# A message-passing network on one Trainium2 core: two stage boundaries taken out, and one wait moved into the stage behind it

**Trace summary.** The page is one execution under the profiler, slowest core; times in us unless marked ns, Lnnn a source line. Parts: engine busy times, 40 slices in busy tenths (PEclk is TensorE's granted clock), DMA queues, the critical chain, the costliest instruction groups (busy, mean ns, idle before and its releaser), DMA issues. The chain is left out here.

```text
span 3494.1 us, 49028 instructions
## 1 busy us (share of the span) xinstructions
PE 2924.1 (84%) x15083; PEld 2135.4 (61%) x15109; DVE 2045.6 (59%) x4851; ACT 1156.3 (33%) x2529; POOL 2036.5 (58%) x2061
## 2 busy tenths in 40 slices
PE   4878878896899999439994996999749979899688
PEld 3666666785555555229992664555639955457577
DVE  7666666974788888899995445100254444214432
ACT  4555552332222222339992221000123311104210
POOL 5777774876777777675555774677567722000064
PEclk9999999998999999759997998999869989999889
DMA  6555553102899988826654233654042254436253
GB/s 196 181 185 184 186 187 121 47 1 67 237 268 264 264 261 258 302 99 199 199 164 146 82 129 121 206 155 131 6 159 66 69 192 159 151 99 207 97 172 107
DMA packets 286321, 552.64 MB, mean 158 GB/s; under 512 B 63009, under 2 KB 181734, under 8 KB 285558
## 3 DMA queue, kind: packets, MB, share of 16 engines
q1 hardware_dynamic: 203238, 390.67, 33.6%
q0 software_dynamic: 82832, 158.84, 16.2%
HBM read 375.63 MB, written 174.69 MB: 157 GB/s over the span
## 5 line engine op out<-in xcount | busy, mean ns | idle before, releaser
L162 POOL DMA_INDIRECT edge_weights<-shares,share_cell x416 | 459.3, 1104 | 223.0 <-PE bank L1575 119.3
L153 POOL DMA_INDIRECT edge_counts<-repeats,count_cell x416 | 412.1, 991 | 144.6 <-issue 116.5
L535 POOL DMA_INDIRECT layer_gnn_sum_rows<-xn_rows,src_cols x416 | 414.5, 996 | 126.6 <-issue 112.0
L1249 POOL DMA_INDIRECT layer_gnn_s_rows<-gat_rows,src_cols x416 | 399.1, 959 | 149.2 <-issue 116.4
L1297 PE MATMUL bank<-layer_gnn_h_nodes,layer_gnn_s_onehot_t 128*128 x1664 | 483.4, 413 | 0.9 <-DVE layer_gnn_s_onehot_t L1318 0.2
L599 PE MATMUL bank<-layer_gnn_sum_onehot,layer_gnn_sum_rows 128*128 128x256 f32 x832 | 269.2, 406 | 94.2 <-DMA layer_gnn_sum_rows<-xn_rows,src_cols 85.0
L1297 PEld LDWEIGHTS bank<-layer_gnn_h_nodes,layer_gnn_s_onehot_t 128*128 128x128 f32 x1664 | 282.8, 189 | 79.4 <-issue 3.8
L1307 ACT ACTIVATE layer_gnn_s_enc<-bank 128x256 f32<-128x256 f32 x416 | 159.4, 383 | 412.7 <-PE bank L1290 406.0
L2867 PE MATMUL bank<-layer_gnn_b_weights,xn_nodes 128*128 128x391 f32 x768 | 254.7, 493 | 33.0 <-DMA layer_gnn_b_weights<-edge_weights 33.0
L1574 PE MATMUL bank<-layer_gnn_w_onehot,layer_gnn_w_part 128*128 128x256 f32 x832 | 250.8, 384 | 12.8 <-DVE layer_gnn_w_part L1619 12.2
L736 DVE TENSOR_TENSOR edge_sums_turned<-edge_sums_turned,bank 128x512 f32 x208 | 143.0, 687 | 158.8 <-PE bank L600 155.7
(11 more groups left out here) (651 smaller groups left out, 6136.0 us busy)
## 6 DMA issues: line engine op xcount, KB each, us to landing
kept_rows<-layer_gnn_s_rows SPq DMA_DIRECT2D x104, 512.0 KB, 4.2
layer_gnn_w_rows<-kept_rows SPq DMA_DIRECT2D x104, 512.0 KB, 4.3
edge_weights<-layer_gnn_sum_zeros SPq DMA_DIRECT2D x108, 400.0 KB
layer_gnn_b_weights<-edge_weights SPq DMA_DIRECT2D x54, 782.0 KB, 4.5
layer_gnn_gcn_sum_counts<-edge_counts SPq DMA_DIRECT2D x50, 836.0 KB, 4.5
layer_gnn_s_dst_across<-in_dst_row SPq DMA_DIRECT2D x104, 256.0 KB
edge_counts<-layer_gnn_no_edges SPq DMA_DIRECT2D x25, 836.0 KB, 8.4
layer_ffn_e_w<-in_l1f_w SPq DMA_DIRECT2D x16, 1024.0 KB
```

The costliest lines, as they stand in the source:

```text
L153: nc.gpsimd.indirect_dma_start(g.counts, bass.IndirectOffsetOnAxis(ap=g.cell[:, sent(t):sent(t) + 1].bitcast(U32), axis=0), g.repeats[:, s ...
L162: nc.gpsimd.indirect_dma_start(g.weights, bass.IndirectOffsetOnAxis(ap=g.share_cell[:, sent(t):sent(t) + 1].bitcast(U32), axis=0), g.share ...
L535: nc.gpsimd.indirect_dma_start(rows[:, t % U, :], None, table, bass.IndirectOffsetOnAxis(ap=g.srcc[:, t:t + 1].bitcast(U32), axis=0)).then ...
L1249: nc.gpsimd.indirect_dma_start(rows[:, t % U, :], None, htable, bass.IndirectOffsetOnAxis(ap=g.srcc[:, t:t + 1].bitcast(U32), axis=0)).the ...
```

**Starting point.**

| what | value |
|---|---|
| runs of the kernel, median (lowest to highest) | 3500.55 us (3499.79 to 3503.44) |
| the profiled execution's own time | 3495.86 us |
| its span, first to last instruction | 3494.1 us |
| PE busy, share of the span | 2924.1 us, 84% |
| DVE, POOL, ACT busy | 2045.6, 2036.5, 1156.3 us |

**Task.**

```
# layer 1, FFN: one expert per node, weighted by its probability
idx = argmax(probs); y_tok = ybuf[idx, pos] * (prb * kept); y = nan_to_num(y_tok)
x = x + y
# layer 2, graph step: weighted sum over edges, and two products
h = x @ weight_l;  agg = segment_sum(edge_val * h[edge_col], edge_row)
x = x + agg + bias_l + x @ weight_r + bias_r         # on the normed x
# layer 3, FFN: H shared by all experts, one second layer per expert
H = gelu(x @ W1 + b1);  assign = argmax(softmax(H @ Wg + bg))
x = x + probs[assign] * (H @ Wd[assign] + bd[assign])
```

**Change tried.** It has three parts, one at each of the three places.

1. `collect_rows` goes. In the first expert FFN the SP queue itself waits for the 32 stores (both semaphores), then issues the 7 loads; the DVE queue adds the pieces at its end. It is all in the stage `experts`.
2. `layer2_sums` goes as a stage. Its queues' code stands behind that of `weighted_products` in the same stage. In place of the barrier the first turned tiles wait for the banks they overwrite (`lifted`), and POOL places counts 97 to 336 in one row.
3. In the gate of layer 3 the ring of rows has two slots, and they lie in the last piece of `wd`. SP's waits for the stores leave the gate and stand on SP in the routing stage (`meanwhile`). Behind them the last piece of `wd` is loaded, with a wait for it. The gate loads the other 7 pieces and the biases.

```diff
-def route(nc, g, name, logits, picks, capacity, slots, r, src, table, place=None):
+def route(nc, g, name, logits, picks, capacity, slots, r, src, table, place=None, meanwhile=None):
...
         @block.sync
         def _(sp):
+            if meanwhile is not None:
+                meanwhile(sp)
             if table is None:
                 return
...
-def collect_rows(nc, g, name, r, picks, held, out=None):
...
@@ layer1_ffn: experts, sync
+                for s in range(2):
+                    sp.wait_ge(stored[s], 16 * NR * (E // 2))
+                for (lo, hi), piece in zip(pieces, back_in):
+                    sp.dma_start(g.acc[:, lo:hi, :], r.back[lo * P:hi * P, :].rearrange("(t p) d -> p t d", p=P)).then_inc(piece, 16)
@@ experts, vector
+                for (lo, hi), piece in zip(pieces, back_in):
+                    dve.wait_ge(piece, 16)
+                    nc.vector.tensor_tensor(g.x[:, lo:hi, :], g.x[:, lo:hi, :], g.acc[:, lo:hi, :], ALU.add).then_inc(collected, 1)
+                dve.wait_ge(collected, len(pieces))
...
-        collect_rows(nc, g, "sw", r, 1, [g.acc])
@@ layer3_ffn: gate
-                RING, HALVES = 3, 2 * ST
...
-                rows_out = gb("rows_out", [P, RING, H3])
...
-                experts += [(bd, across(a.l3f_bd))]
+                rows_out = wd[:, NF - 1, :].rearrange("p (k h) -> p k h", k=RING)
...
+                experts = of_experts[0:NF - 1] + [(bd, across(a.l3f_bd))]
...
-                    for k in range(RING):
-                        sp.wait_ge(rows_stored[k], 16 * ((ST - 1 - k) // RING + 1))
                     sp.wait_ge(experts_in, 16 * len(experts))
                     sp.wait_ge(nodes_stored, 16)
...
-            route(nc, g, "top_route", logits, 1, None, None, r, None, None)
+            def last_of_experts(sp):
+                for k in range(RING):
+                    sp.wait_ge(rows_stored[k], 16 * ((ST - 1 - k) // RING + 1))
+                sp.dma_start(*of_experts[NF - 1]).then_inc(last_in, 16)
+                sp.wait_ge(last_in, 16)
+
+            route(nc, g, "top_route", logits, 1, None, None, r, None, None, meanwhile=last_of_experts)
@@ weighted_products: gpsimd
-            place_counts(nc, g, pool, COUNTED[0], COUNTED[1])
+            place_counts(nc, g, pool, COUNTED[0], COUNTED[2])
@@ weighted_products: tensor, behind the products
+            def turn(t):
+                if t >= 4:
+                    pe.wait_ge(placed, t - 3)
+                else:
+                    pe.wait_ge(lifted, 8 + t + 1)
...
+            pe.wait_ge(held, 16 * len(pairs))
+            for t in range(AHEAD):
+                turn(t)
+            for t in range(ST):
+                if t + AHEAD < ST:
+                    turn(t + AHEAD)
+                if t >= 4:
+                    pe.wait_ge(added, t - 3)
+                else:
+                    pe.wait_ge(lifted, 8 + 4 + t + 1)
...
-def layer2_sums(nc, g, wl, wr):
...
-        @block.gpsimd
-        def _(pool):
-            place_counts(nc, g, pool, COUNTED[1], COUNTED[2])
...
-        weighted_products(nc, g, a, table, bias, pairs)
-        layer2_sums(nc, g, wl, wr)
+        weighted_products(nc, g, a, table, bias, pairs, wl, wr)
```

More of the change, by code:

```diff
@@ L2117, in layer1_ffn @@
             rows, xt, ht, y = sb2("rows", [P, 2, NR, D]), sb2("xt", [P, 2, SLOTS]), sb2("ht", [P, NF, SLOTS]), sb2("y", [P, 2, NR, D])
+            pieces = [(lo, min(lo + 4, NT)) for lo in range(0, NT, 4)]
+            back_in, collected = [sem(f"back_in{c}") for c in range(len(pieces))], sem("collected")
             block = s2.enter_context(nc.Block(g.tag + "experts"))
@@ L2793, in vector, with weighted_products @@
                                     ALU.subtract, ALU.mult).then_inc(self.by_dve, 1)
-def weighted_products(nc, g, a, table, bias, pairs):
+def weighted_products(nc, g, a, table, bias, pairs, wl, wr):
     S, w = 6, -(-NODES // 8)
@@ L2807, in weighted_products @@
             "rows_stored", "listed", "fetched", "used", "done", "lifted", "numbered", "biased", "held"))
+        turned, placed, product, added, stat, aggr = (sem(n) for n in ("turned", "placed", "product", "added", "stat", "aggr"))
+        xnt = sb("xnt", [P, 4, 2, P])
+        AHEAD = 3
         norm = StepNorm(nc, g, "l2_norm", stack, (0, 4, LN_FIRST, NT))
@@ L2870, in _ @@
                 last.then_inc(used, 1)
+            def turn(t):
[3 more added lines that the diff above has]
+                    pe.wait_ge(lifted, 8 + t + 1)
+                for c in range(2):
+                    last = nc.tensor.transpose(g.ps[t % 4][:, c * P:(c + 1) * P], g.xn[:, t, c * P:(c + 1) * P], g.ident[:, :])
+                last.then_inc(turned, 1)
+            pe.wait_ge(held, 16 * len(pairs))
[8 more added lines that the diff above has]
+                    pe.wait_ge(lifted, 8 + 4 + t + 1)
+                bank = g.ps[4 + t % 4][:, 0:D]
+                for c in range(2):
+                    nc.tensor.matmul(bank, g.acct[:, c, t * P:(t + 1) * P], wl[:, c, :], start=(c == 0), stop=False)
+                pe.wait_ge(placed, t + 1)
+                for c in range(2):
+                    last = nc.tensor.matmul(bank, xnt[:, t % 4, c, :], wr[:, c, :], start=False, stop=(c == 1))
+                last.then_inc(product, 1)
         @block.scalar
@@ L2882, in _ @@
                     nc.scalar.activation(g.acct[:, b // 4, at:at + w], g.ps[b][:, 0:w], ACT.Copy).then_inc(lifted, 1)
+            for t in range(ST):
+                act.wait_ge(turned, t + 1)
+                if t >= 4:
+                    act.wait_ge(product, t - 3)
+                nc.scalar.activation(xnt[:, t % 4, :, :], g.ps[t % 4][:, 0:D].rearrange("p (c n) -> p c n", c=2), ACT.Copy).then_inc(placed, 1)
         @block.vector
```

80 lines of the change are left out of this document (5 added, 75 removed).

**Predicted.** The prediction saw most stages bound by PE, but targeted three stretches where no engine computes, 32.4 us together. Gains of 5.4 + 14.9 + 10.4 = 30.7 us off the 3500.55 us median gave 3469.8 us, range 3464 to 3480.

**Effect.** Change in run time: -1.0%.

The changed kernel took 3466.6 us, median of four runs (3464.3 to 3469.0), against 3501.5 us for the kernel before in the same comparison (3499.8 to 3503.4). The ratio is 0.9897, with a 95% interval of 0.9885 to 0.9910: 34.9 us by the medians, 31.5 to 40.3 by the interval. The forecast was 3469.8 us with a range of 3464 to 3480. The profiled execution of the changed kernel took 3466.76 us with a span of 3465.0.

What follows compares the result with a forecast made beforehand.

Steps and rivals of the forecast that it cites:

- Rival B: First expert FFN: SP must wait for the returned rows' confirmation as POOL did; part 1 gives only 0.55 us; chance 0.08.
- 2149.3: First expert FFN: forecast landing of the last return, its issue at 2146.68 plus 2.6 us.
- the 15.8 that the range had for DVE alone: Layer 2's sums: gain in us if DVE alone sets their end; used for the range's lower end.
- The terms of PE and DVE: Layer 2's sums: they start right behind the last product, 14.35 us sooner, plus 1.5 us for the clock.
- the 1.5 us for the clock: Layer 2's first turns and weight product: without PE's idle gap the clock stays full, saving 0.89 + 0.59 us.
- the short end was seen four times, the long once: Layer 2's merged stage: reason for taking POOL's stage end as 3.0 us, not 8.7, so a gain of 14.9.
- rival A: Layer 2's merged stage: POOL's long stage end stays, gain 9.2 us in place of 14.9; total 3475.5 us; chance 0.28.
- the 8.7 of the earlier trace rows: Layer 3's routing: median us to landing for the 1 MB load, forecast as covered by 13 us.
- 8.3 us against 4.2: Layer 3's gate: a ring slot has 8.3 us before reuse; its store's traffic is over after 4.2, so no stall.
- allowed 1 us for them: End of layer 3's gate: ring of two costed at 0, with 1 us as bound because the last tiles come closer.
- the 4.7 us from the profiled execution: Whole kernel: the runs' median lay 4.7 us above the profiled execution; the forecast carried the same difference.
- rivals C and D: C: ring of two stalls DVE, slower than before, chance 0.03 (0.05 milder). D: change moves nothing, 3500.5 us, chance 0.04.

Runs made afterwards that it cites:

- part1_alone: The kernel before with only the first part of the change (SP waits for the returned rows itself): 3492.67 us, ratio 0.9988 to the kernel before.
- part2_alone: The kernel before with only the second part (weighted product and sums of layer 2 in one stage): 3482.42 us, ratio 0.9962 to the kernel before.
- the parts alone: Three kernels, each the kernel before with one part of the change: ratios 0.9988, 0.9962 and 0.9973 to the kernel before, in order of the parts.

**Why the prediction was right, and where it was not.**

**What bounds the kernel.** The step that carried everything was to look for stretches in which no engine computes. There were 32.4 us of them, and 30.5 went in the profiled execution. The 84% of PE told nothing about them, and its work stayed the same.

**Part 1**: 5.4 forecast, 5.5 to 5.8 in four executions. The rest of layer 1's stage behind the loads was as long as before (15.19 for 15.22). Rival B fell with the rows of part1_alone, and the records of the kernel before put the confirmation at 2149.2, where I had 2149.3.

**Part 2**: 14.9 forecast, 14.2 to 14.8 in the three executions of the whole change, 16.0 in part2_alone, near the 15.8 that the range had for DVE alone. The terms of PE and DVE held: the turns stand behind the product, and the 1.5 us for the clock are there (the sums are that much shorter, from the first turn to DVE's end). POOL was to end at 52.7 us behind the product and ended at 52.8 to 53.4. But the step that gave it is the weak one. I took 3 us for the stage end because "the short end was seen four times, the long once". The runs show that this counted the wrong thing: the length goes with the number of indirect DMAs in the stage. What I wrote for rival A (the merged stage ends with more placements than any of the four short ones) pointed at the right variable, and only the fall between 222 and 240 saved the forecast. The number of this term is right by luck. Had the length gone on rising by 0.08 us to 242, it would by estimate have been 10.6 us in place of 1.98, POOL would have started the next layer 8.6 us later, and the part would have been worth 6 us, less than rival A gave it.

**Part 3**: 10.4 forecast, 10.3 in every execution. The routing kept its length, and SP's load was covered by more than I said: alone in the queues it took 4.9 us from issue to landing, where I had taken the 8.7 of the earlier trace rows. That is the middle of two groups: four loads issued close together at the gate's start took 11.0 to 15.7 us, and four among the stores 5.8 to 6.4. The ring cost nothing, under 0.2 us in the gate's stretch, but the margin that I gave for it was not the one that counts. I set 8.3 us against 4.2; the trace has 8.3 against 6.6 at the slowest store, and 3.2 against 2.6 at the last tiles. I had named those tiles and allowed 1 us for them, without a row.

**The sum**: 30.7 forecast against 30.5 in the two traces. The profiled execution was forecast at 3465.2 and measured at 3466.76. The median came out 3.2 us under the forecast. The forecast takes the 30.7 us off the median of before, which is what carrying the 4.7 us from the profiled execution comes to, and by the medians the change gave 34.9. The 4.7 us themselves look like scatter and not like a fixed distance: in the changed kernel the profiled run lay 0.2 us from the median. In three comparisons the gain was 34.9, 30.6 and 35.0 us by the medians, while the three traces have 30.3 to 30.9 at the three places. The median of before was 3501.5 us in the first comparison and 3495.0, 3497.4 and 3496.7 in the three later ones. Whether the 4 us or so beyond the traces' sum in two comparisons are more than scatter is left open: the parts alone, at 4.2, 13.3 and 9.4, don't add up to it.

Nothing of rivals C and D was seen. Of the range's two ends the lower was the one that was needed, which I had set by DVE alone ending the sums and 1 to 3 us of scatter.

**What to carry to other kernels.**

Stage ends are found not by busy shares but by stretches in which nobody computes, and each has one engine that comes last: ask what it does there that the next stage needs. A store or a queue's closing that the next stage doesn't need belongs beside it, and sometimes a shape does as much as a move: 53 rows became 128, and 8 of 10 us were gone. Before two stages are merged, or work is laid beside a stage, count what its slowest queue issues there: its own length follows that number, and here its stage end did too, up and down. And where a ring is made smaller, take the margin where the tiles come closest, not in the middle of the stage.

**What the runs showed of the hardware.**

- POOL's stage end behind indirect DMAs takes 1.8 to 9.3 us. In the stages of layer 2's product and sums and in its routing it repeats to 0.1 us for the same number, and rises by 0.08 us for each one issued since the last stage end (200: 7.18, 208: 7.83, 222: 8.96), until it falls back (240: 1.90); an earlier fall lies between 60 (4.95) and 133 (2.15). The Trainium skill, "DMA: Bandwidth & Descriptors", section "Anatomy of one DMA — SWDGE (gpsimd) path", has a fixed cost of about 2.0 us for one such DMA. That is near the shortest stage ends seen here and says nothing of the rise; for that the measurement decides.
- A store of 512 KB from 128 partitions was confirmed 2.6 to 3.4 us after its issue, and 4.3 to 6.7 in a few cases, mostly just behind a load of 1 MB. One of 212 KB from 53 partitions took 10.7 (53 rows of 4 KB; one engine of sixteen busy). The smaller transfer was about four times slower than the larger one mostly was.
- One placement more in a stage that POOL bounds went with 2 and 4 us more in the two executions that have it (255.0 and 256.9 against 253.0 on the mean of twelve), where its issue takes 1.26. The twelve scatter from 251.8 to 254.1, so the size is uncertain, and why it should be more than the issue isn't shown.
